# Where the mixture layer's preparation and attention's last products stand in the order of the engines

### What does this kernel compute?

```python
def mixture(x):                          # x: layernormed, (16, 512, 128)
    xn = rms_norm(x, gamma_x)
    se = rms_norm(slot_embeds, gamma_slot)               # 8 experts x 64 slots
    logits = einsum('bsd,etd->bset', xn, se)
    dispatch = softmax(logits, axis=1)                   # over tokens
    slots = einsum('bsd,bset->betd', xn, dispatch)
    h = gelu(slots @ w1)
    processed = h @ w2
    combine = softmax(logits.reshape(b, s, e * t), axis=-1)   # over slots
    return einsum('bnd,bsn->bsd', processed.reshape(b, e * t, d), combine)
x = x + layernorm(attention(layernorm(x)))
x = x + layernorm(mixture(layernorm(x)))
```

### Which lines change?

Each engine's preparation becomes `preface(n)`, one small piece behind each of the 20 slots of step B - 1: slot-embedding moments at 0, token moments at 1, and so on to the eight maxima at slots 15 to 19. Of step B, the leftover slots are cut per engine into stretches: the first stands before the mixture's first step (on GpSimd and for the greater part of VectorE behind or at the end of it), and the others between the parts of that step, `attention(k)`. TensorE's one wait for all banks is split in two: for the score banks ahead of the first logits, and for attention's output and shared banks ahead of the first slot sums. The later steps of the mixture keep their order. The diff, cut where it only moves code into small functions:

```diff
-        def banks_free(pe):
+        def scores_free(pe):
 
             pe.wait_ge(exp_ok, 2 * SLOTS * B)
+
+        def outputs_free(pe):
+
             pe.wait_ge(oT_ok, GROUPS * B)
             pe.wait_ge(y_ok, B)
...
-                finish_attention(step, *moe.vector(dve, x_ok))
+                finish_attention(step, *moe.vector(dve, x_ok), (0, 6, SLOTS))
-                finish_attention(step, *moe.gpsimd(pool))
+                finish_attention(step, *moe.gpsimd(pool), (0, SLOTS))
-                finish_attention(step, *moe.scalar(act))
+                finish_attention(step, *moe.scalar(act), (0, 5, 11, SLOTS))
-                finish_attention(step, *moe.tensor(pe))
+                finish_attention(step, *moe.tensor(pe), (0, 3, 5, 11, SLOTS))
...
+        def cast_token(f, fu):
+            dve.wait_ge(tokenT_ok, f + 1)
+            nc.vector.tensor_copy(tokenT_bf[:, :], tokenT[:, fu, :]).then_inc(tokenT_bf_ok, 1)
+
+        def split_top(f, fu):
+            dve.wait_ge(top_ok, 8 * f + 4)
+            upto(dve, row_mm, f)
+            nc.vector.tensor_scalar(top_parts[:, :, 0], top[:, fu, 0:T], -1.0, None,
+                                    ALU.mult).then_inc(hi_ok, 1)
+            dve.wait_ge(hi_ok, f + 1)
+            nc.vector.scalar_tensor_tensor(top_parts[:, :, 1], top[:, fu, 0:T], -1.0, top_parts[:, :, 0],
+                                           ALU.mult, ALU.subtract).then_inc(parts_ok, 1)
+
+        def normalize_input(g):
+            dve.wait_ge(ln_x.rstd_done, g + 1)
+            normalize(nc, ln_x, lambda t: a[:, t, :], lambda t: x[:, g, t, :]).then_inc(a_ok, 1)
+
+        def take_mean_square(g):
+            dve.wait_ge(a_ok, g + 1)
+            take_moments(core, dve, rms, lambda t: a[:, t, :], g + 1)
+
+        def take_unit(g):
+            dve.wait_ge(rrms_ok, g + 2)
+            upto(dve, token_ok, g)
+            upto(dve, tokenT_mm, g)
+            for t in range(T):
+                last = nc.vector.tensor_scalar(unit[:, t, :], a[:, t, :], rrms[:, t:t + 1], None, ALU.mult)
+            last.then_inc(unit_ok, 1)
+
+        def take_input_moments(h):
+            dve.wait_ge(x_before, h + 1)
+            take_moments(core, dve, ln_x, lambda t: x[:, h, t, :], h)
+
+        def step(s, u, attention=None):
...
+                    cast_token(f, fu)
+                if s == 0 and i == 0:
+                    attention(0)
...
-        def start():
-            early_free(dve)
-            take_moments(core, dve, rms, lambda t: slot_raw[:, t, :], 0)
-            step(-3, 1)
-            nc.vector.memset(ones[:, :], 1.0)
-            nc.vector.memset(token[:, :, :, D:D + 1], 1.0)
-
-        def norm_slots():
-
-            dve.wait_ge(rrms_ok, 1)
-            for t in range(T):
-                last = nc.vector.scalar_tensor_tensor(slot_n[:, t, :], slot_raw[:, t, :], rrms[:, t:t + 1],
-                                                      gamma_slot_row[:, :], ALU.mult, ALU.mult)
-            last.then_inc(made, 1)
-            step(-2, 0)
-
-        def take_slotT():
-
-            dve.wait_ge(made, 2)
-            nc.vector.tensor_copy(slotT[:, :], ps[:, BK_TURNED, :]).then_inc(made, 1)
-            dve.wait_ge(made, 3)
-            nc.vector.tensor_copy(slotT_bf[:, :], slotT[:, :]).then_inc(made, 1)
-            step(-1, 1)
-
-        def remainder():
+                take_input_moments(h)
+
+        def preface(n):
+            if n == 0:
+                early_free(dve)
+                take_moments(core, dve, rms, lambda t: slot_raw[:, t, :], 0)
+                nc.vector.memset(ones[:, :], 1.0)
+                nc.vector.memset(token[:, :, :, D:D + 1], 1.0)
+            if n == 1:
+                take_input_moments(0)
+            if n == 5:
+                dve.wait_ge(rrms_ok, 1)
+                for t in range(T):
+                    last = nc.vector.scalar_tensor_tensor(slot_n[:, t, :], slot_raw[:, t, :], rrms[:, t:t + 1],
+                                                          gamma_slot_row[:, :], ALU.mult, ALU.mult)
+                last.then_inc(made, 1)
+            if n == 6:
+                normalize_input(0)
+            if n == 7:
+                take_mean_square(0)
+            if n == 9:
+                dve.wait_ge(made, 2)
+                nc.vector.tensor_copy(slotT[:, :], ps[:, BK_TURNED, :]).then_inc(made, 1)
+            if n == 10:
+                dve.wait_ge(made, 3)
+                nc.vector.tensor_copy(slotT_bf[:, :], slotT[:, :]).then_inc(made, 1)
+                take_unit(0)
+            if n == 11:
+                take_input_moments(1)
+            if n == 13:
+                normalize_input(1)
+            if n == 14:
+                take_mean_square(1)
+                cast_token(0, 0)
+            for i in range(8):
+                if n == (15, 15, 16, 16, 17, 18, 18, 19)[i]:
+                    top_unit(0, 0, i)
+                    if i == 3:
+                        split_top(0, 0)
+            if n == 18:
+                take_unit(1)
+                take_input_moments(2)
+
+        def first(attention):
             late_free(dve)
             nc.vector.memset(slot_out[:, :, D:D + 1], 1.0)
-            run_steps(dve, step, 0, 3, 11, B + 1)
-
-        return start, norm_slots, take_slotT, remainder
+            step(0, 0, attention)
+            attention(1)
+
+        def rest():
+            run_steps(dve, step, 1, 3, 11, B + 1)
+
+        return preface, first, rest
...
-        def start():
-            take_rrms(pool, 0)
-            step(-3, 1)
-
-        return start, lambda: step(-2, 0), lambda: step(-1, 1), lambda: run_steps(pool, step, 0, 3, 11, B + 1)
+        def preface(n):
+            if n == 2:
+                take_rrms(pool, 0)
+            if n == 3:
+                take_rstd(core, pool, ln_x, 0)
+            if n == 8:
+                take_rrms(pool, 1)
+            if n == 12:
+                take_rstd(core, pool, ln_x, 1)
+            if n == 13:
+                take_token(0, 0)
+            if n == 16:
+                take_rrms(pool, 2)
+            if n == 19:
+                take_rstd(core, pool, ln_x, 2)
+
+        def first(attention):
+            step(0, 0)
+            attention(0)
+
+        return preface, first, lambda: run_steps(pool, step, 1, 3, 11, B + 1)
...
-                upto(act, rank_mm, 4 * (f - 1))
-                nc.scalar.copy(top_row[:, 1 - u, :, :], row_ps[0:2, 0:E_T].rearrange(
-                    "r (i p) -> r i p", i=T)).then_inc(row_ok, 1)
+                    if s == 0 and i in (1, 2):
+                        attention(i)
...
-        def start():
-            core.wait_weights(act)
-            early_free(act)
-
-        def remainder():
+        def preface(n):
+            if n == 0:
+                core.wait_weights(act)
+                early_free(act)
+            if n == 13:
+                keep_tokenT(0, 0)
+            if n == 17:
+                keep_top_row(0, 0)
+
+        def first(attention):
+            attention(0)
             late_free(act)
-            run_steps(act, step, 0, 1, 13, B)
-
-        return start, lambda: None, lambda: step(-1, 1), remainder
+            step(0, 0, attention)
+
+        return preface, first, lambda: run_steps(act, step, 1, 1, 13, B)
...
                     for k in ((0, 1), (2,), (3,))[i - 1] if live(f) else ():
                         top_unit(f, k)
+                    if s == 0:
+                        attention(i)
                 subtract_top(s, u, 3)
-            elif live(f):
-                pe.wait_ge(tokenT_bf_ok, f + 1)
-                for i in range(T):
-                    top_unit(f, i)
-                top_rows(f)
             if live(s):
+                if s == 0:
+                    outputs_free(pe)
...
-        def transpose_slots():
-            early_free(pe)
-            pe.wait_ge(made, 1)
-            for t in range(T):
-                last = nc.tensor.transpose(ps[:, BK_TURNED, t * P:t * P + P], slot_n[:, t, :], core.ident[:, :])
-            last.then_inc(made, 1)
-
-        def first_maxima():
-            pe.wait_ge(made, 4)
-            step(-1, 1)
-
-        def remainder():
-            banks_free(pe)
-            run_steps(pe, step, 0, 1, 13, B)
-
-        return lambda: None, transpose_slots, first_maxima, remainder
+        def preface(n):
+            if n == 0:
+                early_free(pe)
+            if n == 7:
+                pe.wait_ge(made, 1)
+                for t in range(T):
+                    last = nc.tensor.transpose(ps[:, BK_TURNED, t * P:t * P + P], slot_n[:, t, :], core.ident[:, :])
+                last.then_inc(made, 1)
+            if n == 12:
+                turn_token(0)
+            if n == 15:
+                pe.wait_ge(made, 4)
+                pe.wait_ge(tokenT_bf_ok, 1)
+                top_unit(0, 0)
+                top_unit(0, 1)
+            if n == 16:
+                top_unit(0, 2)
+                top_unit(0, 3)
+            if n == 17:
```

(109 more changed lines are left out.)

### What does the profiler show before the change?

The page is one execution under the profiler, slowest core; times in us unless marked ns, Lnnn a source line. Parts: engine busy times, 40 slices in busy tenths (PEclk is TensorE's granted clock), DMA queues, the critical chain, the costliest instruction groups (busy, mean ns, idle before and its releaser), DMA issues.

```text
span 1395.5 us, 30107 instructions
## 1 busy us (share of the span) xinstructions
PE 1282.3 (92%) x10596; PEld 780.6 (56%) x10596; DVE 1115.4 (80%) x3149; ACT 832.8 (60%) x1540; POOL 642.7 (46%) x954
## 2 busy tenths in 40 slices
PE   4989899887879999999999999986999999999997
PEld 2656666665545454444555454433567667666674
DVE  5899998767788999999999998864677777777763
ACT  3444445555358888888888888764444444453543
POOL 3444544566545666666666666452222223222211
PEclk9999999999889999999999999997999999999999
DMA  6000000003223333333333333200000000000000
GB/s 192 27 1 1 1 1 1 3 8 107 79 65 102 108 109 108 110 107 108 109 112 110 112 110 103 64 3 1 1 8 16 9 8 16 9 8 16 9 16 16
DMA packets 61303, 73.03 MB, mean 52 GB/s; under 512 B 5540, under 2 KB 50020, under 8 KB 61156
## 3 DMA queue, kind: packets, MB, share of 16 engines
q1 hardware_dynamic: 61156, 71.13, 17.4%
HBM read 32.77 MB, written 29.36 MB: 45 GB/s over the span
## 4 chain that ended last, share of the span: by engine, by line
PE 72%; DVE 12%; issue 5%; DMA 4%; ACT 4%; POOL 3%; SPq 1%; POOLq 0%; DVEq 0%; ACTq 0%
PE ps L1273 9%; PE ps L1219 6%; PE ps L526 5%; PE ps L1765 4%; PE ps L1813 4%; PE ps L1803 4%; PE ps L1701 4%; PE ps L1791 4%; PE ps L1233 3%; DVE att_stacks L266 3%; PE ps L1714 3%; DMA att_prep<-att_prep 3%; PE ps L503 2%; PE ps L1346 2%; PE ps L513 2%
## 5 line engine op out<-in xcount | busy, mean ns | idle before, releaser
L1133 ACT ACTIVATE att_e<-ps 128x512 f32<-128x512 f32 x640 | 349.1, 602 | 63.5 <-PE ps L1219 58.9
L1085 POOL TENSOR_SCALAR_AFFINE_SELECT att_e<-att_e 128x512 f32<-128x512 f32 (+1 forms) x320 | 174.7, 547 | 205.7 <-ACT att_e L1133 194.7
L1219 PE MATMUL ps<-att_stacks 50*128 50x384 bf16 (+3 forms) x1024 | 215.3, 305 | 13.9 <-ACT att_e L1133 9.3
L1233 PE MATMUL ps<-att_stacks 48*128 48x384 bf16 (+3 forms) x1024 | 209.2, 305 | 8.1 <-DVE att_top L948 3.9
L1273 PE MATMUL ps<-att_e,att_v 128*32 128x256 f32 (+2 forms) x2560 | 207.6, 397 | 7.4 <-POOL att_e L1085 5.8
L945 DVE TENSOR_REDUCE att_top<-ps 128x2 f32<-128x1024 f32 x128 | 155.1, 1215 | 24.5 <-PE ps L1253 22.8
L1219 PEld LDWEIGHTS ps<-att_stacks 50*128 50x128 bf16 x1024 | 70.1, 95 | 164.2 <-issue 72.4
L947 DVE TENSOR_REDUCE att_top<-ps 128x2 f32<-128x768 f32 x128 | 121.6, 950 | 12.6 <-PE ps L1253 11.0
L1475 DVE TENSOR_REDUCE moe_top<-ps 128x1 f32<-128x512 f32 x128 | 84.4, 681 | 13.0 <-PE ps L1694 12.9
L1253 PEld LDWEIGHTS ps<-att_future_bf 64*128 64x128 bf16 x1280 | 73.8, 96 | 23.3 <-issue 1.3
L1253 PE MATMUL ps<-att_future_bf 64*128 64x128 bf16 (+1 forms) x1280 | 83.1, 206 | 0.0
(11 more groups left out here) (204 smaller groups left out, 2920.2 us busy)
## 6 DMA issues: line engine op xcount, KB each, us to landing
att_stacks<-att_laid_out SPq DMA_DIRECT2D x128, 192.0 KB
att_laid_out<-att_prep SPq DMA_DIRECT2D x32, 384.0 KB, 2.9
att_prep<-att_prep SPq DMA_DIRECT2D x64, 128.0 KB, 2.4
att_laid_out<-att_prep SPq DMA_DIRECT2D x32, 256.0 KB, 3.0
x<-in_x SPq DMA_DIRECT2D x16, 256.0 KB, 3.1
att_laid_out<-att_prep SPq DMA_DIRECT2D x32, 128.0 KB, 2.9
out<-x SPq DMA_DIRECT2D x16, 256.0 KB, 2.3
att_stacks<-att_top_row SPq DMA_DIRECT2D x64, 8.0 KB
```

Source lines behind the costliest of these rows:

```text
L1085: nc.gpsimd.affine_select(blocks, blocks, pattern, ALU.is_ge, 0.0, 0, -1).then_inc(causal_ok, 1)
L1133: nc.scalar.activation(e[:, j, i * N:i * N + N], ps[:, BK_SCORE + i, :], ACT.Exp, scale=DH ** -0.5).then_inc(exp_ok, 1)
L1219: last = nc.tensor.matmul(ps[:, BK_SCORE + i, c:c + N - tile * P], k_stack[rows, u, pair, tile * P:tile * P + P], q_stack[rows, u, pair, t ...
L1233: nc.tensor.matmul(top_bank(n, i)[:, c:c + (qt + 1) * P], q_stack[rows, u, head // 2, qt * P:qt * P + P], k_stack[rows, u, head // 2, 0:(q ...
```

### What were the times without the change?

| | |
|---|---|
| time, median of 3 runs | 1396.57 us (1396.56 to 1397.67) |
| the profiled execution | 1397.29 us, span 1395.5 us |
| PE busy | 1282.3 us (92%) |
| DVE busy | 1115.4 us (80%) |
| ACT busy | 832.8 us (60%) |
| POOL busy | 642.7 us (46%) |

### What was expected?

No engine was taken as full from attention to the mixture; in-order waits set the pace. 22.4 us gained by an earlier first step, less 1 and 0.5 us, gave about 21 us: 1375.5 us, range 1369 to 1384.

### What happened to the run time?

The edit saved 1.2% of the run time.

| | before | after |
|---|---|---|
| median | 1396.57 us (1394.44 to 1397.67, 4 runs) | 1381.52 us (1377.68 to 1383.26, 4 runs) |
| ratio | 1 | 0.9881, 95% interval 0.9859 to 0.9904 |
| the profiled execution | 1397.29 us, span 1395.5 | 1380.14 us, span 1378.4 |

The account below looks back on a forecast made before the run.

Parts of the forecast that it names:

- the tail: Behind the last exponential, ending near 951 us: after about 2.5 us of attention products, TensorE starts the first step near 953.5, not 975.93.
- Both gaps of the exponentials: ScalarE's last attention batch: gaps of 3.74 and 4.50 us, put down to the preparation blocks, go; copies and waits cost 2 us.
- GpSimd sits up to 13.5 us on the first moments: Last attention batch: GpSimd, which also masks the exponentials, waits this long at the preparation blocks, so both gaps arise.
- The first step loses the 4.6 us: Mixture's first step: 30.5 us against a 25.9 us mean, excess goes; attention's products and two waits add 5 to 6 us.
- The second step loses half a microsecond: Mixture's second step: perhaps half a microsecond lost behind VectorE's late normalization.

### Why was the prediction right, and where its sizes were off?

The direction and the range held: 1381.5 us against 1375.5 forecast, 1369 to 1384. The gain was 13 to 20 us instead of 21.

The main cause of the gain is that the preparation and the first maxima run in the slots of the last attention batch. With the preparation alone in the slots, and attention's last products ahead of the mixture's first step, the kernel took 1376.5 us, 0.9874 of the time before (0.9839 to 0.9910), no less of a gain than the changed kernel's (0.9881); with the interleaving alone and the preparation in blocks it took 1394.1 us, 0.9991 (0.9969 to 1.0013), none. The stretch from the last exponential to the opening of the first step, the tail, shrank from 19.88 to 2.19 us; the forecast had it about 16 us shorter, it was 17.7 us. With the preparation alone in the slots it was 6.84 us, so 13.0 us of this are the preparation's and 4.7 us the interleaving's.

A part of the gain that the prediction left out is TensorE's clock. From the last exponentials of the batch before the last to the end of the first step TensorE was busy about 70 us before and 60 us after, for nearly the same products. Before, TensorE waited for other engines several times there, up to 3.71 us, and the granted clock was 0.72 in the stretch ahead of the first step and 0.90 in the step; after, it was 1.00 (2.4 GHz) in both.

Point by point:

- *Both gaps of the exponentials, 8.2 us, should go, for 2 us of new waits and copies.* Both did go (0.75 us is left of the first, 0.43 us of the second), but a new one of 3.68 us came in slot 15, where TensorE waits 2.80 us for VectorE's cast. Counted from the last exponentials of the batch before, the last exponential came 3.7 us earlier, not 6.2. This term was mis-sized: new waits and copies came to 4.6 us, for the 2 us had no share for VectorE's own pieces, and VectorE's normalization took 2.75 us beside GpSimd's token product instead of 1.11. With that product four slots later it took 1.20 us, and the gap shrank to 2.13 us. With the cast moved ahead of the normalization a gap of 2.42 us came one slot later.
- *GpSimd sits up to 13.5 us on the first moments before its slots may go on.* This reading was wrong: a wait view gives the longest wait without its place. GpSimd's timeline before shows the 13.53 us at the tail, and only 1.73 us ahead of the first block. The masks of the last batch stood still for shorter times: behind the first block until 924.16 us, behind the second until 939.81 us.

```profile
920.89 0.20 POOL L1459 TENSOR_TENSOR moe_mean_sq<-moe_rms_moments 128x4 f32<-128x4 f32 x1 [1.73 <-DVE moe_rms_moments L228]
...
924.16 1.96 POOL L1085 TENSOR_SCALAR_AFFINE_SELECT att_e<-att_e 128x256 f32<-128x256 f32 x4
...
939.81 1.59 POOL L1085 TENSOR_SCALAR_AFFINE_SELECT att_e<-att_e 128x512 f32<-128x512 f32 x3
...
972.86 0.20 POOL L1459 TENSOR_TENSOR moe_mean_sq<-moe_rms_moments 128x4 f32<-128x4 f32 x1 [13.53 <-DVE moe_rms_moments L228]
```

That the blocks made the two gaps was right all the same: before, ahead of the scores that end each gap, TensorE waited for a mask.

```profile
925.08 1.08 PE L1273 MATMUL ps<-att_e,att_v 128*32 128x256 f32 x8 [2.03 <-POOL att_e L1085]
...
940.50 1.51 PE L1273 MATMUL ps<-att_e,att_v 128*32 128x384 f32 x8 [3.13 <-POOL att_e L1085]
```

- *The first step loses the 4.6 us by which it was too long and gains 5 to 6 us of attention's products.* Right in sum, and better than forecast: 29.52 us after 29.93. Beside the 25.41 us of the undisturbed second step before, the old first step was 4.5 us too long, which is gone, and the new one is 4.1 us longer for attention's products: their three sets took 0.60, 0.60 and 1.05 us, and the wait ahead of the slot sums, which the code has for attention's output, 1.70 us. The 5 to 6 us were too much in part because the output projection was priced at 1.91 us, its time at a granted clock of 0.50 (1.2 GHz); at 1.00 it took 1.05 us. And the old excess was not only VectorE's lateness: TensorE waited 1.55 us for VectorE there, but 2.9 of the 4.5 us were its own busy time, 28.03 us at a granted clock of 0.90 against 25.14 us at 1.00.

```profile
981.61 0.38 PE L1707 MATMUL ps<-att_prep 2*128 2x512 bf16 x1 [1.55 <-DVE att_stacks L1495]
```

- *The second step loses half a microsecond behind VectorE's late normalization.* It lost 4.3 us. This is the step that failed: the layernorm that had made TensorE wait in the old first step was taken for removed, but it was only moved, to the end of VectorE's first step and so ahead of the second. There TensorE waited 2.77 us for VectorE, and behind the wait its granted clock was 0.93 instead of 1.00. With the same layernorm put into VectorE's idle time within the first step, the second took 25.40 us at 1.00 instead of 29.7.

So the interleaving is worth about 1 us as written: it spares the first step a wait that the second then pays. From the last exponentials of the batch before the last to the end, the trace with attention's products ahead of the first step is 461.8 us long and the changed kernel's 460.8 us; that is less than the spread of the runs of either kernel (6.5 and 5.6 us), so it is not shown as a gain in time.

The sum, forecast against traces: 2.5 us less gained in the slots, 3.8 us more lost in the second step and 0.4 us by which the unchanged code ahead of the last batch took longer, set against 1.5 us more gained at the tail and 1.4 us in the first step. That is 3.8 us less than the 20.9 forecast, and gives the 17.1 us of the two traces; the 2 us from there to the difference of the medians lie within the spread of the runs. That the forecast came within about 6 us of the measured time is in part luck: the tail and the first step came out 2.9 us better than forecast and so hid nearly half of the 6.3 us by which the slots and the second step came out worse.

### What carries over to other kernels?

A preparation chain that stands between two stages can be cut into single links and laid into the slots of the stage before, each a few slots ahead of its use: here that alone gave the gain. Where work is moved from ahead of a step to behind it, look at what its engine does first in the next step; a cost of a moved instruction is only gone if it lands in idle time of its own engine. When a wait view is read, look up in the timeline where its longest wait lies. And compare traces from the point on where the kernels differ: here they reached it up to 3.7 us apart.

### What did the runs show of the hardware?

VectorE's four normalizing instructions on 128x128 floats took 1.11 us with GpSimd idle, 2.75 us with GpSimd busy from 939.74 to 943.66 us, and 1.20 us with one mask beside the first of them and almost nothing beside the rest. In the slow case one of the four took 1317 ns, about as long as GpSimd's product (1.27 us), where the median of this instruction from 915 to 1100 us is 341 ns. The Trainium skill, in "SBUF — State Buffer", section "Who interferes with whom", says that a VectorE instruction in a two-port mode and a GpSimd instruction lock each other out for a whole instruction, and that a tensor_scalar can be in such a mode; these rows agree.

TensorE's granted clock fell in one kernel and not in the other behind the same wait, with the same order of work around it. The rows are stretches of the first step, from the end of its long wait on: the changed kernel, then the one with the token product later (columns: stretch, length, busy time and instructions of PE, weight loads, VectorE, ScalarE, GpSimd, then the granted clock).

```profile
967.70:974.00 6.30, 5.94 (x46) 5.00 (x47) 2.25 (x8) 3.07 (x6) 0.00 (x0) 1.00 0.01 3
```

```profile
963.50:970.50 7.00, 6.86 (x44) 6.03 (x45) 1.36 (x6) 2.39 (x4) 0.00 (x0) 0.76 0.01 2
```

In both the engine had waited 1.70 us ahead. At 0.76, a mean of stretches at 2.4 and at 1.2 GHz, the second kernel's slot sums took 2.90 us instead of 2.02. In the kernel with the cast moved it was 0.76 as well, and the first step took 30.9 us. What decided between the two is not shown. Here a microsecond or two gained ahead of such a wait was lost again behind it, and single traces should be compared stretch by stretch, with the clock beside them.
